# Moving the low parts of three normed rows from VectorE to GpSimd in the attention steps of a decoder layer

### What is the reference?

```python
x = x + linear_attention(layernorm(x), W)                      # q, k = elu + 1; KV and k_sum over the row
x = x + cross_attention(layernorm(x), ctx, Wq, Wk, Wv, ...)    # softmax over 77 context rows
x = x + moe(layernorm(x), ...)    # shared expert + top 2 of 8 experts, gelu, gates renormed
# layernorm: (x - mean) / sqrt(var + 1e-5)
```

### What does the change do?

The three subtractions that make the low parts go from VectorE to GpSimd, in a step's order: second norm, third norm, first norm, then `rstd` as before. The factor 16 moves into the norm (variance plus epsilon is divided by 256 ahead of the power), so that the high part is a plain copy and the low part a plain subtraction. Two low parts stay on VectorE: the one of the first batch at the start and that of the last but one and last batch of the third norm behind the steps. VectorE now waits for the low part of the batch before when it writes the next normed row.

```diff
@@ -350,16 +350,6 @@
 
             eng.wait_ge(s["ones_set"], 1)
 
-        def steps(eng, step, first, end):
-
-
-            for i in range(-2, first):
-                step(i)
-            with eng.Fori(first, end) as i:
-                step(i)
-            for i in range(end, B + LAG + 1):
-                step(i)
-
         SPLIT_STEPS = {3: (1, 0), 5: (2, 0), 7: (1, 1), 9: (2, 1)}
 
         def stream(eng, body):
@@ -616,13 +606,25 @@
                                base=0, pattern=[[1, P]], channel_multiplier=-1).then_inc(s["ident_set"], 1)
 
             def step(i):
-                if not isinstance(i, int) or i < B + LAG - 1:
-
-                    pool.wait_ge(s["var_ready"], i + 3)
-                    pool.tensor_tensor(rstd[:, :], var_eps[:, :], minus_half[:, :], ALU.pow)\
-                        .then_inc(s["rstd_ready"], 1)
-
-            steps(pool, step, LAG, B)
+                if live(i - 2):
+                    got(pool, "hi2_ready", i - 2)
+                    pool.tensor_tensor(halves16[1][:, :, 1, :], xn[1], halves16[1][:, :, 0, :], ALU.subtract)\
+                        .then_inc(s["lo2_ready"], 1)
+                if live(i - 4) and i <= LAST + 2:
+                    b = i - 4
+                    got(pool, "hi3_ready", b)
+                    pool.tensor_tensor(rows16[:, b * TB:(b + 1) * TB, D:2 * D], xn[2], rows16[:, b * TB:(b + 1) * TB, 0:D],
+                                       ALU.subtract).then_inc(s["lo3_ready"], 1)
+                if live(i + 1) and i != -1:
+                    got(pool, "hi1_ready", i + 1)
+                    pool.tensor_tensor(halves16[0][:, :, 1, :], xn[0], halves16[0][:, :, 0, :], ALU.subtract)\
+                        .then_inc(s["lo1_ready"], 1)
+                pool.wait_ge(s["var_ready"], i + 3)
+                pool.tensor_tensor(rstd[:, :], var_eps[:, :], minus_half[:, :], ALU.pow)\
+                    .then_inc(s["rstd_ready"], 1)
+
+            for i in range(-2, LAST + 4):
+                step(i)
 
 
             pool.wait_ge(s["logits_done"], B)
@@ -692,7 +694,7 @@
                 got(act, f"xn{n + 1}_ready", b)
                 if not (isinstance(b, int) and b == 0):
                     act.wait_ge(s[f"turned{n + 1}"], 16 * b)
-                act.activation(halves16[n][:, :, 0, :], xn[n], ACT.Copy, scale=A_SCALE).then_inc(s[f"hi{n + 1}_ready"], 1)
+                act.activation(halves16[n][:, :, 0, :], xn[n], ACT.Copy).then_inc(s[f"hi{n + 1}_ready"], 1)
 
             def norm_first(b):
 
@@ -716,8 +718,7 @@
 
                 got(act, "xn3_ready", b)
                 act.wait_ge(s["x2_stored"], (b + 1) * 16)
-                act.activation(rows16[:, ds(b * TB, TB), 0:D], xn[2], ACT.Copy, scale=A_SCALE)\
-                    .then_inc(s["hi3_ready"], 1)
+                act.activation(rows16[:, ds(b * TB, TB), 0:D], xn[2], ACT.Copy).then_inc(s["hi3_ready"], 1)
 
             def copy_prob(b):
 
@@ -882,7 +883,7 @@
 
             def layer_norm(n, b):
 
-                got_if(dve, f"hi{n + 1}_ready", b - 1)
+                got_if(dve, f"lo{n + 1}_ready", b - 1)
                 if n == 1 and isinstance(b, int) and b == 0:
                     dve.wait_ge(s["cols_done"], 1)
                 for t in range(TB):
@@ -891,11 +892,11 @@
                                            rstd[:, n * TB + t:n * TB + t + 1], ALU.subtract, ALU.mult)
                 op.then_inc(s[f"xn{n + 1}_ready"], 1)
 
-            def low(n, b):
-
-                got(dve, f"hi{n + 1}_ready", b)
-                dve.scalar_tensor_tensor(halves16[n][:, :, 1, :], xn[n], A_SCALE, halves16[n][:, :, 0, :],
-                                         ALU.mult, ALU.subtract).then_inc(s[f"lo{n + 1}_ready"], 1)
+            def low_first():
+
+                got(dve, "hi1_ready", 0)
+                dve.tensor_tensor(halves16[0][:, :, 1, :], xn[0], halves16[0][:, :, 0, :], ALU.subtract)\
+                    .then_inc(s["lo1_ready"], 1)
 
             def split_shared(which, half, chunk):
 
@@ -967,9 +968,8 @@
             def low_third(b):
 
                 got(dve, "hi3_ready", b)
-                dve.scalar_tensor_tensor(rows16[:, ds(b * TB, TB), D:2 * D], xn[2], A_SCALE,
-                                         rows16[:, ds(b * TB, TB), 0:D], ALU.mult, ALU.subtract)\
-                    .then_inc(s["lo3_ready"], 1)
+                dve.tensor_tensor(rows16[:, ds(b * TB, TB), D:2 * D], xn[2], rows16[:, ds(b * TB, TB), 0:D],
+                                  ALU.subtract).then_inc(s["lo3_ready"], 1)
 
             def invert_sum(b):
 
@@ -993,8 +993,8 @@
                     for tt in range(TB):
                         op = dve.bn_aggr(mv[:, n, tt, :], stats[:, n, tt, :])
                 chain(op, "stats_step", i + 3)
-                dve.tensor_scalar(var_eps[:, :].rearrange("p (n t) -> p n t", n=3), mv[:, :, :, 1], LN_EPS, None,
-                                  ALU.add).then_inc(s["var_ready"], 1)
+                dve.tensor_scalar(var_eps[:, :].rearrange("p (n t) -> p n t", n=3), mv[:, :, :, 1], LN_EPS,
+                                  1.0 / (A_SCALE * A_SCALE), ALU.add, ALU.mult).then_inc(s["var_ready"], 1)
 
             def split(c):
 
@@ -1022,13 +1022,14 @@
                         layer_norm(n, b)
                 if i == -1:
                     layer_norm(0, 0)
-                    low(0, 0)
+                    low_first()
                     for k in range(DK):
                         dve.wait_ge(s["proj_hi"], k + 1)
                         op = dve.scalar_tensor_tensor(proj16[:, k, 1, :], flat_stage[k][:, 0:3 * D], W_SCALE,
                                                       proj16[:, k, 0, :], ALU.mult, ALU.subtract)
                     op.then_inc(s["proj_lo"], 1)
                 elif live(i + 1):
+                    got(dve, "hi1_ready", i)
                     dve.scalar_tensor_tensor(shift[:, :], mv[:, 0, :, 0], -1.0, rstd[:, 0:TB], ALU.mult, ALU.mult)\
                         .then_inc(s["shift_ready"], 1)
                 if live(i - 1):
@@ -1037,10 +1038,6 @@
                     chain(dve.tensor_scalar(zden[:, :], bank_st[:, :, D], ATTN_EPS, None, ALU.add),
                           "z_step", 2 * b + 1)
                     dve.reciprocal(zinv[:, :], zden[:, :]).then_inc(s["z_step"], 1)
-                if live(i - 2):
-                    low(1, i - 2)
-                if live(i - 4):
-                    low_third(i - 4)
                 if live(i - 3):
                     invert_sum(i - 3)
                 if live(i - 1):
@@ -1059,8 +1056,6 @@
                     split(0)
                 elif i == LAST + 2:
                     split(3)
-                if live(i + 1) and i != -1:
-                    low(0, i + 1)
                 if live(i + 2) and i <= 0:
                     sums(i, 0, i + 2, len(sums_of) == 1)
                 if live(i):
```

### What does the profiler show before the change?

The page is one execution under the profiler, slowest core; times in us unless marked ns, Lnnn a source line. Parts: engine busy times, 40 slices in busy tenths (PEclk is TensorE's granted clock), DMA queues, the critical chain, the costliest instruction groups (busy, mean ns, idle before and its releaser), DMA issues.

```text
span 771.6 us, 21959 instructions
## 1 busy us (share of the span) xinstructions
PE 739.3 (96%) x6919; PEld 617.6 (80%) x6919; DVE 593.3 (77%) x1796; ACT 413.6 (54%) x936; POOL 228.5 (30%) x221
## 2 busy tenths in 40 slices
PE   3999999999888999999999999999999999999995
PEld 2677677777677888888888888888888888878783
DVE  4589999998868889999776667667667777777774
ACT  4577667666776666766633333333333334555552
POOL 2110110110110257666212333332333333333333
PEclk9999999999999999999999999999999999999998
DMA  5666987874372179998724443455544443444541
GB/s 148 173 169 162 225 207 181 215 151 83 78 198 84 59 234 314 306 295 265 202 60 71 70 66 57 64 66 68 71 64 59 65 67 66 73 74 73 72 66 21
DMA packets 163123, 97.29 MB, mean 126 GB/s; under 512 B 105260, under 2 KB 158408, under 8 KB 163016
## 3 DMA queue, kind: packets, MB, share of 16 engines
q1 hardware_dynamic: 149720, 78.81, 42.1%
q0 software_dynamic: 13296, 17.09, 13.0%
HBM read 38.73 MB, written 36.15 MB: 97 GB/s over the span
## 4 chain that ended last, share of the span: by engine, by line
PE 88%; DVE 4%; DMA 4%; ACT 1%; SPq 1%; issue 1%; POOL 0%; DVEq 0%; ACTq 0%; POOLq 0%
PE bank_kv L1389 9%; PE bank_kv L1390 9%; PE bank_kv L1391 9%; PE bank L1366 6%; PE bank L1368 6%; PE bank L1367 6%; PE bank_st L1368 6%; PE bank_st L1366 6%; PE bank_st L1367 6%; PE bank_kv L1487 5%; PE bank_kv L1382 5%; PE bank_st L1466 4%; PE bank_st L1447 3%; PE bank L1494 3%; PE bank_kv L1383 2%; DMA w_parts<-w_parts 1%
## 5 line engine op out<-in xcount | busy, mean ns | idle before, releaser
L1389 PE MATMUL bank_kv<-w_parts,expert_buffers 128*128 (+1 forms) x656 | 179.0, 273 | 2.9 <-DVE expert_buffers L1009 2.9
L748 ACT ACTIVATE expert_buffers<-bank_st,bias_columns 128x256 f32<-128x256 f32 (+1 forms) x248 | 108.2, 437 | 136.8 <-DVE expert_buffers L1009 77.7
L1391 PE MATMUL bank_kv<-w_parts,expert_buffers 128*128 (+1 forms) x656 | 179.0, 273 | 0.0
L1390 PE MATMUL bank_kv<-w_parts,expert_buffers 128*128 (+1 forms) x656 | 178.9, 273 | 0.0
L748 ACT ACTIVATE expert_buffers<-bank,bias_columns 128x256 f32<-128x256 f32 (+1 forms) x246 | 107.2, 436 | 128.6 <-PE bank L1368 97.9
L1009 DVE SCALAR_TENSOR_TENSOR expert_buffers<-expert_buffers 128x256 f16<-128x256 f32 x328 | 138.9, 425 | 22.6 <-ACT expert_buffers L754 13.0
L1008 DVE TENSOR_SCALAR expert_buffers<-expert_buffers 128x256 f16<-128x256 f32 x260 | 82.3, 316 | 62.9 <-ACT expert_buffers L748 55.6
L668 POOL DMA_INDIRECT out<-expert_buffers,token x71 | 117.3, 1652 | 18.7 <-issue 18.5
L1366 PE MATMUL bank<-expert_buffers,w_parts 128*128 128x256 f16 (+1 forms) x368 | 87.0, 248 | 0.7 <-ACT expert_buffers L748 0.7
L1368 PE MATMUL bank_st<-expert_buffers,w_parts 128*128 128x256 f16 (+1 forms) x368 | 87.1, 249 | 0.0
L1368 PE MATMUL bank<-expert_buffers,w_parts 128*128 128x256 f16 (+1 forms) x368 | 87.1, 249 | 0.0
(11 more groups left out here) (214 smaller groups left out, 1559.0 us busy)
## 6 DMA issues: line engine op xcount, KB each, us to landing
rows_by_expert<-w_parts SPq DMA_DIRECT2D x12, 795.0 KB, 5.4
stage_w<-in_L_ffn_Wfc SPq DMA_DIRECT2D x9, 512.0 KB, 5.4
stage_w<-in_L_ffn_Wproj SPq DMA_DIRECT2D x9, 512.0 KB, 5.7
rows<-in_x SPq DMA_DIRECT2D x16, 256.0 KB, 4.9
x_residual<-rows SPq DMA_DIRECT2D x16, 256.0 KB, 2.5
expert_buffers<-x_residual SPq DMA_DIRECT2D x16, 256.0 KB, 3.7
out<-expert_buffers SPq DMA_DIRECT2D x16, 256.0 KB, 5.0
w_parts<-in_L_ffn_Wfc SPq DMA_DIRECT2D x7, 512.0 KB, 5.9
```

What stands on the lines that cost most here:

```text
L748: act.activation(spare[:, at], hid_of(c)[:, 0:width(G)], ACT.Gelu_apprx_tanh, bias=bias, scale=UNSCALE).then_inc(s["gelu_done"], 1)
L1389: pe.matmul(y, g[:, 0, tile(t)], w_hi, start=f == 0 and t == 0, stop=False, skip_group_check=True)
L1390: pe.matmul(y, g[:, 0, tile(t)], w_lo, start=False, stop=False, skip_group_check=True)
L1391: op = pe.matmul(y, g[:, 1, tile(t)], w_hi, start=False, stop=f == FC - 1, skip_group_check=True)
```

### How fast was the old version?

| | before |
|---|---|
| time, median of 3 runs (lowest, highest) | 774.11 us (773.34, 774.57) |
| span of the profiled execution | 771.6 us |
| busy, share of the span: TensorE / VectorE / ScalarE / GpSimd | 96% / 77% / 54% / 30% |
| chain that ended last: TensorE / VectorE / DMA | 88% / 4% / 4% |
| from one `rstd` to the next, steps 7 to 12 | 11.90 us each |
| the same, steps 13, 14, 15 | 11.67, 11.53, 11.66 us |
| busy in 105 to 117 us: TensorE / VectorE / ScalarE / GpSimd | 11.94 / 11.40 / 8.08 / 1.32 us |
| DMA share, mean of 16 engines, in 105 to 117 us | 0.95 |

### Faster or slower?

The edit cost 0.57% of the run time.

The changed kernel takes 779.06 us (median of four runs, 777.59 to 779.79) against 773.73 us (773.27 to 774.57): 5.3 us slower. The ratio on record is 1.0057, with a 95% interval of 1.0044 to 1.0070; the two medians by themselves give 1.0069. The profiled execution has a span of 775.9 us, 4.3 us more than before; it is the fastest of the four (777.59 us).

A forecast was written before the change was run, and what follows sets the result against it. It took a loop through VectorE and TensorE, both nearly full, to set the 11.90 us steps. 774.1 + 2.8 for late scores - 0.8 at the end gave 776.1 us; it predicted 776.0, between 771.0 and 782.0.

The forecast's parts named there:

- the side: Whole kernel: slower, given chance 0.50, against 0.25 for faster and 0.25 for within 0.2%.
- what VectorE gives up buys nothing: Steady attention steps: removing three VectorE subtractions, 2.0 us a step, mostly lengthens the add's wait for TensorE; worth about nothing.
- the loop that sets the step: Steady 11.90 us steps: VectorE's add, sums, variances, key parts, features, score maximum, exponentials, then TensorE's transposes, projections, value product.
- the add that waits for TensorE: VectorE's add at 110.53, after TensorE's value product: already waits 0.19 us, and freed VectorE time mostly makes that longer.
- the chain from the low part to TensorE: Third low part ends 1.2 us later; second norm's transpose, issued behind the third's, lands at 114.9; scores up to 0.8 us late.
- The 1.3 us for one subtraction: GpSimd's low part over 512 columns with two inputs: estimated 1.3 us, at least about 0.9 us.
- a loss of a quarter of a microsecond in each of eleven steps: Attention steps: late scores, mostly absorbed by short waits before the exponentials, leave 0.25 us a step, 2.8 us over 11.
- 0.4 us of slack: Before the scores: spare time between the second norm's transpose landing, 3.3 us after its start, and TensorE wanting it.
- the last steps, which were to give back 0.8 us: Last two attention steps, where TensorE has gaps: may give back 0.8 us.

### Why was the prediction right on the side and short on the size?

**The main cause, shown.** The change delays the third norm's low part, and with it the transposes that SyncE issues in a fixed order, and TensorE waits for them. GpSimd makes the second norm's low part first (1.16 us) and the third's after it (1.13 us); VectorE had needed 0.68 us each. The third's transposes start 5.88 us after the step's scores instead of 5.07, and TensorE's waits for transposes grow from 4.7 to 12.5 us. With only these transposes started late, 5.91 us after the scores, and every low part on VectorE, the kernel took 777.46 us against 774.58 (ratio 1.0036, 1.0022 to 1.0049, where the change has 1.0057): the lateness alone gives over half of the loss. With all three subtractions on GpSimd but the third norm ahead of the second on VectorE, ScalarE and GpSimd, it took 774.88 us (ratio 1.0003, 0.9990 to 1.0017): the loss is gone. So the order, not the engine alone, costs the time.

**Right: what VectorE gives up buys nothing.** The prediction said that the three subtractions stand ahead of a wait for TensorE, outside the loop that sets the step. VectorE lost 23.1 us of busy time, and of the twelve steps from 54 to 198 us, counted from one `rstd` to the next, none became shorter by more than 0.01 us. Where the freed time went was named in part only: the prediction sent it to the add that waits for TensorE, and that wait grew just from 0.19 to 0.44 us in one steady step. Most of it became a wait that was not there before, for ScalarE's features, 13.4 us over nine steps (54 to 160 us).

**Right: the chain from the low part to TensorE.** The prediction put the end of the third low part 1.2 us later than before; it was 0.8 us later (5.85 against 5.03 us after the scores). The 1.3 us for one subtraction, an estimate from a one-input pass of 0.29 us over 128 columns, was 0.15 us too high, and two of them stand in a row.

**Near in sum, wrong in form: a loss of a quarter of a microsecond in each of eleven steps, 2.8 us.** Twelve steps lost 2.5 us in the profile, but in lumps: six kept the length of before and six took 12.07 to 12.47 us. The prediction left 0.4 us of slack between the landing of the second norm's transpose and TensorE's need of it, reckoned with the median landing of 3.3 us; landings run from 3.0 to 4.5 us, so a small delay already costs in some steps. With the third low part alone on GpSimd its transposes started only 0.37 us later, and the kernel took 776.45 us against 774.3 (ratio 1.0024); in its profile the twelve steps lost 0.9 us, and another 1.4 us went behind them, where TensorE's clock fell.

**Failed: the last steps, which were to give back 0.8 us.** They cost another 1.3 us: the three steps after the twelve went from 29.72 to 31.03 us. The prediction counted on TensorE's gaps there to be filled by a freer VectorE, and left out that the same late transposes reach these steps. In the first of the three, TensorE's weight loads before (two lines) and in the changed kernel (two lines):

```profile
203.15 0.48 PEld L1516 LDWEIGHTS bank<-w_parts 128*128 128x128 f16 x12 [1.16 <-DVE w_parts L1056]
...
204.97 0.36 PEld L1435 LDWEIGHTS bank<-w_parts 128*128 128x128 f16 x12 [0.39 <-DMA w_parts<-rows]
```

```profile
204.77 0.55 PEld L1511 LDWEIGHTS bank<-w_parts 128*128 128x128 f16 x12
...
208.37 0.36 PEld L1430 LDWEIGHTS bank<-w_parts 128*128 128x128 f16 x12 [2.09 <-DMA w_parts<-rows]
```

The freer VectorE did end a wait of 1.16 us, but TensorE only came earlier to the router's logits and waited there 2.09 us for the third norm's transposes, 0.39 us before. The next scores then started 1.84 us after `rstd` instead of 0.95, and the second of the three steps took 11.35 us instead of 9.97. In that step TensorE's granted clock fell to 0.52 for 3.5 us too, and the share of the two causes is open. With all three subtractions on GpSimd and the third norm first, the three steps took 28.89 us, 0.83 less than before: about the gain that was predicted shows once the transposes are not late. Between -0.8 and +1.3 lie 2.1 of the 3.1 us between the predicted 776.0 and the measured 779.06 us. The profiled execution is 4.3 us longer than that of before and the medians differ by 5.3 us; it was the fastest of its four, and the remaining 1 us is not located.

**The other cause that was tried, GpSimd disturbing VectorE,** is true of the chip and not of this change. With idle subtractions on GpSimd beside the unchanged kernel, VectorE's subtractions took 1.55 and 1.64 us instead of 0.68 and the time rose to 801.93 us (ratio 1.0349). In the changed kernel VectorE's operations beside GpSimd's keep their length (a mean of 480 against 470 ns for the linear attention's add, 413 against 413 for the row sums), because its own subtractions with two inputs in SBUF have gone. Where one was put back, the third norm's on VectorE beside the second's on GpSimd, it took 1.10 us and the kernel 776.21 us against 774.3 (ratio 1.0021).

### What carries over to other kernels?

Before work moves to an idle engine, follow each result to who waits for it: here 2 us a step off a nearly full VectorE were worth nothing in the steps, and 0.8 us of lateness of one of the three results cost most of a loss of 0.6%. When several results move to one engine in a row, put first the one that the fixed order behind it needs first. A slack read from a median is not a slack, if the thing that follows it varies by more.

### What was not expected of the hardware?

Operations with two inputs in SBUF on VectorE and GpSimd at once nearly take turns. In the run with idle subtractions, VectorE's 0.68 us operation, issued 0.17 us after GpSimd's of 1.16 us, ended 1.72 us after the latter's start (101.77 to 103.49), about the sum of both. With the third norm's subtraction put back on VectorE, it ran from 107.77 to 108.87 while GpSimd's ran from 107.16 to 108.32: it ended 0.55 us after GpSimd's. The Trainium skill, "SBUF — State Buffer", section "Who interferes with whom", says that a VectorE instruction with two SBUF inputs contends with a GpSimd instruction that reads SBUF, and that one with at most one SBUF input, outside the modes in which it uses two ports, does not; the trace agrees on both counts, with 1.55 to 1.64 us for 0.68 and with 480 ns for 470.

In the changed kernel's attention steps TensorE's clock fell once, near their end (stretch, busy of each engine, granted clock, DMA):

```profile
210.30:213.80 3.50, 3.47 (x27) 2.56 (x28) 2.29 (x9) 3.23 (x10) 0.00 (x0) 0.52 0.18 65
```

The granted clock is 0.52 there, about the lower of the two levels, 1.2 of 2.4 GHz, after TensorE had idled 1.83 and 0.83 us in the four microseconds ahead of it. What it cost here is not separated. The scores and the small products behind them, which began as it fell, took 1.50 us (210.33 to 211.83) instead of 0.99 before. With the third norm first on three engines the clock was 0.65 in 208 to 212 us too, but it fell behind the scores (0.99 in 208.2 to 209.2), and that step took 10.03 us, against 9.97 before.

In one run the price can be read. With only the third norm's low part on GpSimd the clock was 0.50, the lower level, in 221.5 to 224.2 us, after TensorE had idled 0.45 and 1.58 us between 217.3 and 219.8. From the last scores to the next `rstd` that kernel took 8.91 us (219.79 to 228.70), where the kernel before, the changed one and four others took 7.52 to 7.54 at a clock of 1.00 (217.81 to 225.34 before): 1.4 us more, and VectorE waited 2.81 us for TensorE there instead of 1.43. The kernel before had idled there 0.37 and 1.45 us, hardly less, and kept its clock.
